# Seven rooms for attention groups, accumulating transfers that add groups in pairs, and one projection per pair

### What is the reference?

```python
xn = layernorm(x)                                   # x: 4 x 4096 x 2048
xc = xn.reshape(N, L, 32, 64)
q, k, v = split(einsum('nlck,cki->nlci', xc, Wqkv) + bqkv, 3)
scores = einsum('nlcd,nled->nldce', q, k) / 8       # per token and d: 32 x 32
attn = softmax(scores, axis=-1)
ctx = einsum('nldcm,nlcd->nldm', attn, v)           # sum over the 32 channels c
s = (ctx.transpose(0, 1, 3, 2) @ Wout + bout).reshape(N, L, 2048)
fuse = silu(xn @ w_gate * s_gate) * (xn @ w_up * s_up)   # int8 weights, 8192 wide
y = x + s * silu(fuse @ w_down * s_down)
```

### Which lines change?

The rooms in `E_b` grow from six to seven and the buffer of the first halving shrinks from three slots to one. For groups 26 to 169 a second accumulating transfer, `add_pair`, adds the odd group's half to the even group's, and one projection of four matmuls serves both; the odd group's room is free after that transfer. The first and the second halving have the weighing of an earlier group between them, and the fused product stands before the third. The distance to the projection is 112 steps in place of 102, 124 in the 160 steps before each of four token tiles of the down part, and 120 for a pair. The starts of the groups follow four pitches in place of two. The load of v is a transfer of its own, and that of k and q begins earlier. What is left out of the diff removes functions that were not in use (`z_copy`, `z_half`, `z_add`, `halve_rest`, `add_groups`) and their counters.

```diff
 G0 = 60
-R1 = 22.3
-R2 = 23.7
-NG1 = int((NU * STEPS - G0) / R1)
+PITCH = [(0, 22.3), (560, 21.9), (2448, 22.7), (4096, 23.4)]
+
+
+def bases():
+    out, S = [], float(G0)
+    for t in range(NG + 8):
+        out.append(int(S))
+        S += [r for a, r in PITCH if a <= S][-1]
+    return out
+
+
+BASE = bases()
 
 
 def base(t):
-    return G0 + int(min(t, NG1) * R1 + max(t - NG1, 0) * R2)
+    return BASE[t]
 
 
 D_EXP = 12
 D_SUM = 48
 D_RZ = 50
-D_ACC = 80
-D_PROJ = 102
+D_ACC = 83
+D_PROJ = 112
+D_NEAR = 124
 F_LAG = 14
 N_A = 25
 
 
...
 BATCH = True
+
+
+P_0, P_1 = 26, 170
+D_PADD = 100
+D_PAIR = 120
 
 
 def paired(t):
-    return False
+    return P_0 <= t < P_1
 
 
 def proj_step(t):
-    return base(t + 1 if BATCH and t > N_A and t % 2 == 0 else t) + D_PROJ
-
-
-ROOM = [t % 5 if t < N_A else (t - N_A + 5) % 6 for t in range(NG)]
+    S = base(t + 1 if BATCH and t > N_A and t % 2 == 0 else t)
+    if paired(t):
+        return base(t) + D_PAIR
+    near = any(-160 <= S - STEPS * (NU + 32 * k) <= 0 for k in range(NTT))
+    return S + (D_NEAR if near else D_PROJ)
+
+
+NROOM = 7
+EARLY = [0, 1, 2, 3, 4, 6]
+CYCLE = [5] + [EARLY[(N_A + i) % 6] for i in range(6)]
+ROOM = [EARLY[t % 6] if t < N_A else CYCLE[(t - N_A) % 7] for t in range(NG)]
 BEFORE = [max([v for v in range(t) if ROOM[v] == ROOM[t]], default=None) for t in range(NG)]
...
+PAIR_IN = [sum(ROOM[v - 1] == ROOM[t - 1] for v in range(1, t + 1, 2) if paired(v)) for t in range(NG)]
+NZ = 1
...
+PADD_T = table(LAST, lambda t: base(t) + D_PADD, [t for t in range(1, NG, 2) if paired(t)])
...
-        E_b = sb("E_b", [128, 6 * 4096], BF16)
+        E_b = sb("E_b", [128, NROOM * 4096], BF16)
...
-            def load_sub(s):
-                e.wait_ge(v_u, 8 * (s - 1))
+            def load_kq(s):
+                e.wait_ge(v_S, 8 * (s - 1))
                 wait_tile(e, s // 8)
                 load_k(s, d_sub[s % 2])
                 o = (s % 2) * 4096
-                e.dma_start(out=qkv[:, o + 2048:o + 4096], in_=qkv_d[s, :, 1024:3072]).then_inc(d_sub[s % 2], 16)
+                e.dma_start(out=qkv[:, o + 2048:o + 3072], in_=qkv_d[s, :, 1024:2048]).then_inc(d_sub[s % 2], 16)
+
+            def load_v(s):
+                e.wait_ge(v_u, 8 * (s - 1))
+                o = (s % 2) * 4096
+                e.dma_start(out=qkv[:, o + 3072:o + 4096], in_=qkv_d[s, :, 2048:3072]).then_inc(d_vs[s % 2], 16)
...
+                if n_sub < NS and base(8 * (n_sub - 1) - 1) + 18 <= S:
+                    load_kq(n_sub)
                     n_sub += 1
+                if n_v < NS and base(8 * (n_v - 1) + 2) + 14 <= S:
+                    load_v(n_v)
+                    n_v += 1
...
             def room_free(t):
                 v = BEFORE[t]
                 if v is not None and paired(v) and v % 2 == 1:
-                    e.wait_ge(v_pair, N_ADDED[v + 1])
+                    e.wait_ge(d_pair[ROOM[v - 1]], 16 * PAIR_IN[v])
                 elif v is not None:
                     e.wait_ge(p_ctx, N_PROJ[v + 2 if paired(v) else v + 1])
                 if t < 4:
...
-            def halve(t, n_max):
+            def halve_first(t):
                 r = t % NZ
                 ev = E_b[:, ROOM[t] * 4096:(ROOM[t] + 1) * 4096].rearrange("p (i f) -> p i f", i=2)
                 l1 = z1[:, r * 2048:(r + 1) * 2048].rearrange("p (i f) -> p i f", i=2)
+                if t >= NZ:
+                    e.wait_ge(v_l2, t - NZ + 1)
+                e.tensor_tensor(l1, ev[:, :, 0:1024], ev[:, :, 1024:2048],
+                                ALU.add)._wait_ge(a_exp, t + 1).then_inc(v_l1, 1)
+
+            def halve_second(t, n_max):
+                r = t % NZ
+                l1 = z1[:, r * 2048:(r + 1) * 2048].rearrange("p (i f) -> p i f", i=2)
                 l2 = z2[:, :].rearrange("p (i f) -> p i f", i=2)
-                b3 = 0 if SUM_V else (t % 2) * 512
-                l3 = z3[:, b3:b3 + 512].rearrange("p (i f) -> p i f", i=2)
-                if z_way(t) == "V":
-                    if t >= NZ:
-                        e.wait_ge(v_l2, t - NZ + 1)
-                    e.tensor_tensor(l1, ev[:, :, 0:1024], ev[:, :, 1024:2048],
-                                    ALU.add)._wait_ge(a_exp, t + 1).then_inc(v_l1, 1)
-                    e.wait_ge(v_l1, N_BY_V[t + 1])
-                else:
-                    e.wait_ge(d_z[r], 16 * n_z(t))
+                e.wait_ge(v_l1, t + 1)
                 e.wait_ge(v_l3, t)
                 o = e.tensor_tensor(l2, l1[:, :, 0:512], l1[:, :, 512:1024], ALU.add)
                 if n_max:
                     o._wait_ge(v_max, n_max)
                 o.then_inc(v_l2, 1)
-                if t and SUM_V:
-                    e.wait_ge(v_l4, t)
-                elif t >= 2:
+
+            def halve_third(t):
+                l2 = z2[:, :].rearrange("p (i f) -> p i f", i=2)
+                b3 = t % 2 * 512
+                l3 = z3[:, b3:b3 + 512].rearrange("p (i f) -> p i f", i=2)
+                if t >= 2:
                     e.wait_ge(p_z, t - 1)
                 e.tensor_tensor(l3, l2[:, :, 0:256], l2[:, :, 256:512],
                                 ALU.add)._wait_ge(v_l2, t + 1).then_inc(v_l3, 1)
...
+                if i == 0 and s >= 2:
+                    e.wait_ge(d_vs[s % 2], 16 * (s // 2))
...
+                if 0 <= t - 1 < NG:
+                    halve_first(t - 1)
+                if 0 <= t - 3 < NG:
+                    weigh(t - 3)
+                if 0 <= t - 1 < NG:
+                    halve_second(t - 1, n_max)
                 while n_fuse < NP and STEPS * (2 * n_fuse + 2) + F_LAG <= S + 8:
                     fuse_math(n_fuse)
                     n_fuse += 1
-                if 0 <= t - 3 < NG:
-                    weigh(t - 3)
...
                 if 0 <= t - 1 < NG:
-                    halve(t - 1, n_max)
+                    halve_third(t - 1)
                     n_l3 = t
-                    if SUM_V:
-                        halve_rest(t - 1)
-                if 0 <= t - 4 < NG and paired(t - 4) and (t - 4) % 2 == 1:
...
                 room = ROOM[t]
                 if paired(t):
                     room = ROOM[t - 1]
-                    e.wait_ge(v_pair, N_ADDED[t + 1])
+                    e.wait_ge(d_pair[room], 16 * PAIR_IN[t])
                 else:
                     e.wait_ge(d_acc[room], 16 * IN_ROOM[t])
                 if first and s:
...
             def add_halves(t):
                 b = ROOM[t] * 4096
                 e.wait_ge(v_uE, t + 1)
                 e.dma_start(out=E_b[:, b:b + 2048], in_=E_b[:, b + 2048:b + 4096],
                             accum_op=ALU.add).then_inc(d_acc[ROOM[t]], 16)
+
+            def add_pair(t):
+                a, b = ROOM[t - 1], ROOM[t]
+                e.wait_ge(d_acc[a], 16 * IN_ROOM[t - 1])
+                e.wait_ge(d_acc[b], 16 * IN_ROOM[t])
+                e.dma_start(out=E_b[:, a * 4096:a * 4096 + 2048], in_=E_b[:, b * 4096:b * 4096 + 2048],
+                            accum_op=ALU.add).then_inc(d_pair[a], 16)
...
                 for t in ACC_T[S]:
                     add_halves(t)
+                for t in PADD_T[S]:
+                    add_pair(t)
```

More of the change, by code:

```diff
@@ L112 @@
 D_RZ = 50
-D_ACC = 80
-D_PROJ = 102
+D_ACC = 83
+D_PROJ = 112
+D_NEAR = 124
 F_LAG = 14
 N_A = 25
-def z_way(t):
-    return "V"
 BATCH = True
-SUM_V = False
+P_0, P_1 = 26, 170
+D_PADD = 100
+D_PAIR = 120
 def paired(t):
-    return False
+    return P_0 <= t < P_1
 def proj_step(t):
-    return base(t + 1 if BATCH and t > N_A and t % 2 == 0 else t) + D_PROJ
-ROOM = [t % 5 if t < N_A else (t - N_A + 5) % 6 for t in range(NG)]
+    S = base(t + 1 if BATCH and t > N_A and t % 2 == 0 else t)
[7 more added lines that the diff above has]
+ROOM = [EARLY[t % 6] if t < N_A else CYCLE[(t - N_A) % 7] for t in range(NG)]
 BEFORE = [max([v for v in range(t) if ROOM[v] == ROOM[t]], default=None) for t in range(NG)]
@@ L188 @@
 PROJ_T = table(LAST, proj_step, PROJ_AT)
-ZC_T = table(LAST, lambda t: base(t) + D_EXP + 8, range(NG))
 LN_T = table(LAST, lambda ti: ln_step(ti) + 14, range(4, 16))
@@ L244, in build_program @@
         fin = sb("fin", [128, 4096], F32)
-        lnz = sb("lnz", [128, 128], F32) if not SUM_V else None
+        lnz = sb("lnz", [128, 128], F32)
         rz = sb("rz", [128, 2 * 128], BF16)
@@ L253, in build_program @@
         sd_c = sb("sd_c", [128, J], F32)
-        zs = sb("zs", [128, 2 * 128], F32) if SUM_V else None
         bst = sb("bst", [128, 2 * 24], F32)
@@ L274, in x_room @@
             return fin[:, 2048:4096] if ti % 2 == 0 else e_f32[:, 5 * 2048:6 * 2048]
-        N7 = 2 if SUM_V else 1
+        N7 = 1
         def p7(k):
-            return pb[6 + k % 2] if SUM_V else pb[7]
+            return pb[7]
         def x_of(n):
@@ L301, in build_program @@
         d_v = sem("d_v")
+        d_vs = [sem(f"d_vs{i}") for i in range(2)]
         d_st = [sem(f"d_st{i}") for i in range(4)]
@@ L304, in build_program @@
         d_s = [sem(f"d_s{i}") for i in range(2)]
```

(62 more changed lines are left out.)

### What did one profiled run look like?

The page is one execution under the profiler, slowest core; times in us unless marked ns, Lnnn a source line. Parts: engine busy times, 40 slices in busy tenths (PEclk is TensorE's granted clock), DMA queues, the critical chain, the costliest instruction groups (busy, mean ns, idle before and its releaser), DMA issues.

```text
span 3050.9 us, 41216 instructions; the slowest of 8 cores (3026.6 to 3050.9 us)
## 1 busy us (share of the span) xinstructions
PE 2946.0 (97%) x14784; PEld 1334.2 (44%) x14784; DVE 2700.9 (89%) x2594; ACT 2152.0 (71%) x2129; POOL 412.6 (14%) x608
## 2 busy tenths in 40 slices
PE   5899999999999999999999999999999999998998
PEld 2344444444444444444444444444444444443443
DVE  4799999999899999999999999999997998997922
ACT  4799888888888888888888878875444544454421
POOL 0011111101010101011101110112221221221220
PEclk9999999999999999999999999999999999999999
DMA  7666566555465555554444454578899899879775
GB/s 230 224 179 183 134 169 174 155 132 163 108 159 132 141 143 136 129 130 115 115 113 128 110 129 114 131 211 266 242 271 307 242 279 299 259 227 314 213 214 198
DMA packets 227752, 558.04 MB, mean 183 GB/s; under 512 B 18016, under 2 KB 110176, under 8 KB 212064
## 3 DMA queue, kind: packets, MB, share of 16 engines
q0 software_dynamic: 86688, 362.34, 44.7%
q1 hardware_dynamic: 140144, 192.97, 19.9%
q10 hardware_dynamic: 720, 0.10, 0.0%
HBM read 225.05 MB, written 83.89 MB: 101 GB/s over the span
## 4 chain that ended last, share of the span: by engine, by line
PE 57%; DVE 20%; issue 10%; DMA 7%; ACT 4%; SPq 0%; DVEq 0%; POOL 0%; ACTq 0%; POOLq 0%
PE pb L1069 20%; PE pb L1033 16%; PE pb L1035 16%; DVE E_b L900 6%; DVE E_b L833 4%; DVE z L854 3%; PE pb L1103 3%; DMA E_b<-E_b 2%; DMA y_fm<-fin 2%; DVE z L860 2%; DMA fin<-s_d 2%; ACT E_b L656 2%; PE pb L1083 1%; DVE gs L757 1%; PE pb L1026 1%
## 5 line engine op out<-in xcount | busy, mean ns | idle before, releaser
L1033 PE MATMUL pb<-xn,wring 128*128 128x512 bf16 x4096 | 1562.7, 382 | 1.2 <-DVE xn L736 0.9
L1035 PE MATMUL pb<-xn,wring 128*128 128x512 bf16 x4096 | 1561.1, 381 | 0.0
L656 ACT ACTIVATE E_b<-E_b 128x4096 bf16<-128x4096 bf16 x256 | 924.1, 3610 | 53.3 <-DVE E_b L842 52.8
L833 DVE TENSOR_TENSOR E_b<-qkv 128x4096 bf16<-128x4096 bf16 x256 | 585.1, 2286 | 54.9 <-PE pb L1103 54.6
L1033 PEld LDWEIGHTS pb<-xn,wring 128*128 128x128 bf16 x4096 | 402.4, 98 | 492.7 <-issue 53.1
L1035 PEld LDWEIGHTS pb<-xn,wring 128*128 128x128 bf16 x4096 | 402.6, 98 | 450.0 <-issue 9.6
L842 DVE TENSOR_TENSOR E_b<-E_b,smax 128x4096 bf16<-128x4096 bf16 x256 | 585.0, 2285 | 0.1
L900 DVE TENSOR_TENSOR E_b<-E_b,u_b 128x4096 bf16<-128x4096 bf16 x256 | 584.9, 2285 | 0.1
L1069 PE MATMUL pb<-xn,wring 128*128 128x512 bf16 x2320 | 522.5, 382 | 0.0
L1069 PE MATMUL pb<-xn,wqkv_b 128*128 128x512 bf16 x1776 | 402.6, 382 | 4.3 <-ACT gs L632 2.8
L1185 POOL DMA_DIRECT2D E_b<-E_b x256 | 225.6, 881 | 1282.7 <-DVE E_b L900 1216.6
(11 more groups left out here) (67 smaller groups left out, 1642.0 us busy)
## 6 DMA issues: line engine op xcount, KB each, us to landing
E_b<-E_b POOLq DMA_DIRECT2D x256, 512.0 KB, 5.7
wring<-wgu_pk POOLq DMA_DIRECT2D x88, 1024.0 KB, 5.2
wring<-wd_pk POOLq DMA_DIRECT2D x145, 512.0 KB, 5.3
wqkv_b<-wd_pk POOLq DMA_DIRECT2D x111, 512.0 KB, 5.5
fuse_d<-gs SPq DMA_DIRECT2D x128, 256.0 KB, 2.1
xn<-fuse_d SPq DMA_DIRECT2D x16, 2048.0 KB, 11.7
qkv_d<-fin SPq DMA_DIRECT2D x48, 512.0 KB, 3.7
qkv<-qkv_d SPq DMA_DIRECT2D x64, 256.0 KB, 4.8
```

The source lines that it names most:

```text
L656: e.activation(ev, ev, AF.Exp)._wait_ge(v_msub, t + 1).then_inc(a_exp, 1)
L833: e.tensor_tensor(ev, q4, k4, ALU.mult).then_inc(v_S, 1)
L1033: e.matmul(pb[2 * (u % 2)][:, 0:TT], wring[:, w + c * 128:w + (c + 1) * 128], rv, start=(c == 0), stop=(c == CH - 1))
L1035: o = e.matmul(pb[2 * (u % 2) + 1][:, 0:TT], wring[:, w + (CH + c) * 128:w + (CH + c + 1) * 128], rv, start=(c == 0), stop=(c == CH - 1))
```

### How fast was the old version?

| | |
|---|---|
| time, median of 3 runs | 3061.69 us (3059.09 to 3062.52) |
| the profiled execution | 3052.44 us, span 3050.9 us on its slowest core |
| spans of the 8 cores | 3026.6 to 3050.9 us, granted clock 0.989 to 0.994 |
| TensorE matmuls busy | 2946.0 us, 97% |
| VectorE busy | 2700.9 us, 89% |
| ScalarE busy | 2152.0 us, 71% |
| transfers E_b to E_b | 256, 512.0 KB each, median 5.7 us from issue to landing |
| VectorE between first and second halving | idle 45.3 us in 256 times, 0.5 us at most |
| VectorE multiply of q and k, idle until a projection freed the room | 54.6 us in 32 times |

### What was predicted before the run?

TensorE, with no idle time, was taken to set the pace in the gate/up part, as long as VectorE keeps up. Sum: 3061.7 - 31 - 17 + 6 = 3020 us, range 3004 to 3042 us.

### Did it help?

Change in run time: -1.3%.

| | before | after |
|---|---|---|
| time, median | 3061.69 us | 3027.39 us over all runs; 3014.74 to 3027.39 us in the undisturbed ones |
| ratio to the kernel before | | 0.9868, 95% interval 0.9844 to 0.9892 |
| profiled execution, span of its slowest core | 3050.9 us | 3013.2 us |
| mean span of the 8 cores | 3038.2 us | 3001.9 us |
| last gate matmul starts at, mean of the cores | 2052.9 us | 2019.5 us |

The kernel is 1.3% faster, about 40 us by the ratio. In the cores' mean the gate/up part gives 33.4 us and the down part 2.8 us. (Two of the five runs of the changed kernel had one die at a lower clock; the ratio leaves them out.)

What follows compares the result with a forecast made beforehand.

Steps and rivals of the forecast that it cites:

- Fewer projections: Gate/up part, groups 26 to 169: four matmuls in place of eight take 0.43 us off each of 72 batches, 31 us.
- Later projections: Down part: projections 10 to 22 steps later cover 4.3 to 9.5 us of the halves' transfers' lateness; 17 us taken off.
- New waits: Gate/up part: VectorE at about 98% and a second transfer of about 5.7 us before a pair's projection; 6 us added.
- Parted halvings: VectorE, gate/up part: parting the halvings takes away the 0.17 us bubble between them, so VectorE should just hold.
- The other side: VectorE falls behind, TensorE waits 0.8 us in each of 72 batches, down waits stay: about 3088 us; chance of slower 0.05.

### Why was the prediction right, and where it was not?

**The time.** Forecast were 3020 us (3004 to 3042) and faster. By the ratio 0.9868 the time is about 3021 us. The total is right, but that it is right to the microsecond is luck. The sum took off 31 us for fewer projections and 17 us for later ones and added 6 us for new waits. By the traces the first term was 28.2 us, the down part gave 2.8 us in place of the 17, the new waits did not come, and 5.2 us of the gate/up part were in no term: two errors against the forecast and two in its favour.

**Fewer projections: right, and the main cause.** The argument was that TensorE sets the pace in the gate/up part, so that four matmuls less in each of 72 batches, 0.43 us, come off the end: 31 us. In the traces a batch takes 0.86 us between its neighbours for 1.30 us before. With the pairing alone taken back the kernel took 3043.62 us (0.9941 of the kernel before, against 0.9868 with it) and the gate/up part ended 28.2 us later. That is 28.2 of the 33.4 us that this part gained, and most of the 36.3 us by which the mean span of the cores fell.

**Later projections: the step that failed.** The forecast took 17 us in the down part from projections 10 to 22 steps (of 0.43 us) later, which were to cover the transfers that add the two halves of a group and land late. The waits for the transfers did vanish, from 20.6 us to nothing (mean of the cores), but 24.2 us of waits for VectorE's third halving came in their place, and the down part went from 979.6 to 976.8 us. At each change of the token tile VectorE stands in the final product for up to 18.8 us, because the 512 KB of attention result that it needs are queued behind two loads of 2 MB. The forecast looked at the largest wait that the trace showed and not at the next one behind it, which was there in small: TensorE waited 3.4 us for the third halving in the kernel before (mean of the cores). With the distance put back to 102 steps alone the kernel took 3011.28 us (0.9837); the down part was 975.4 us, with 19.5 us of waits for transfers again and 1.3 us for VectorE. With the load of the attention result alone issued earlier, ahead of those two loads, it took 2985.74 us (0.9755) and the down part fell to 949.8 us. With both it took 3026.5 us (0.9888) and the down part 990.4 us. So the longer distance is worth 41 us once VectorE isn't held, and nothing as long as it is.

**New waits: overestimated.** The forecast allowed 6 us, for VectorE at 98% and for pairs whose second transfer lands late. VectorE came to 96 to 97%, and all waits of TensorE for another engine or a transfer from 300 to 1980 us were 12.0 us, 13.4 us before. The 98% were worked out from 94%, the lower of two stretches read (94 and 97%); from 97% the same working would have given more than 100%. Over 600 to 1950 us VectorE was busy 95.0% before and 96.0% after, while a group started every 10.67 and 10.40 us (10.7 and 10.3 us forecast). Loads of gate and up weights, in the same queue as the accumulating transfers, held TensorE for 0.3 to 2.9 us per core (mean 1.6), a wait that seven of the eight cores before did not have. The second transfer is at most part of the reason: with the pairing taken back seven of the cores still had it (mean 0.8).

**Parted halvings: right in kind, by the traces.** Putting the weighing of another group between the first and the second halving was to remove an idle time of 0.17 us per group on VectorE. The second halving started 1.39 us after the first when it came right behind it; the weighing, which does not need the first halving, starts 1.13 us after it: 0.26 us. With the halvings one behind the other again the gate/up part ended 6.0 us later, but the timed ratio (0.986, interval 0.9802 to 0.9917) is too wide to show it. That would be the rest of the gate/up gain (33.4 less 28.2 us), but this is not shown; what seven rooms and the new pitches did by themselves was not tried.

**The other side** (VectorE falls behind, each pair waits 0.8 us, about 3088 us) did not happen in the gate/up part: the projections waited at most 0.7 us per core for their transfers there, and the sums not at all for VectorE. Its other half, waits that stay in the down part, did: 24.2 us after 24.0 us.

### What carries over to other kernels?

Work taken off the engine that has no idle time comes off the end almost in full (28.2 of 31 us here), and its price can be read from the start-to-start gap around a batch. A wait removed at one point of a congested stretch is worth only what the next wait in that stretch leaves: look at what every engine does in the same 30 us before the gain is booked. A small load that an in-order engine needs soon belongs ahead of large loads in its queue.

### What did the runs show of the hardware?

A wait of TensorE cost more than its own length: with 21.7 us of waits less (24.2 us gone, 2.5 us new) the down part shortened by 27.0 us, and between the two kernels with the early load 32.8 us of waits made 40.6 us, 1.24 us for each us of wait both times. The granted clock in the stretches around the waits was 0.92 to 0.97 with them and 1.00 without (1.00 is the 2.4 GHz level); in 10 us in which TensorE stood still for most of the time, at the longest wait (14.36 us), it was 0.50, the 1.2 GHz level.

A VectorE instruction that waited for the one right before it started 0.26 us later than one that did not need it (1.39 against 1.13 us after a halving of 2048 elements per partition), though that halving signals a semaphore in both cases. The Trainium skill, "VectorE: DVE Perf Modes", section "The DRAIN you can't avoid", reports a chain of eight copies that took the same time with a semaphore after each and with one after the last alone. No run here varies the signal, so that is not tested; the 0.26 us here came with the wait for the direct predecessor.

An accumulating transfer of 512 KB within the core's memory took 5.8 us at the median from issue to landing in the changed kernel. With both edits (early load, distance 102) it took up to 10.7 us in the gate/up part, and 26.7 us at the last tile change, while three loads of 2 MB were under way.
